# Third attention stage: eight scores, one turn of maxima, two evictions and the input rounding in other slots

## Chip, cores and metric

One core of one Trainium2 chip. The metric is the device time of the whole program in microseconds, as the median of several runs; lower is better.

## What is computed

Three attention layers and a feed-forward layer, one after another, over 128 sequences of 128 tokens with 256 channels (fp32):

```python
x = _L0_xattn_ref(x, ctx_1024, L0_mask, wq, wk, wv, gamma, beta)   # grouped convolutions, 8 heads, layer norm
...
attn1 = _mha(x, x, x, look_ahead_mask, ...);            out1 = _layernorm(x + attn1, ln1_g, ln1_b)
attn2 = _mha(enc_output, enc_output, out1, padding_mask, ...)
out2 = _layernorm(out1 + attn2, ln2_g, ln2_b)
ffn = relu(out2 @ ffn_w1 + ffn_b1) @ ffn_w2 + ffn_b2;   return _layernorm(out2 + ffn, ln3_g, ln3_b)

def _mha(v, k, q, mask, ...):                            # 16 heads of depth 16
    logits = einsum("bhqd,bhkd->bhqk", qh, kh) / sqrt(depth) + mask * -1e9
    out = einsum("bhqk,bhkd->bhqd", softmax(logits), vh)
    return out @ wo + bo
```

The change is in the layer `attn2` and the layer norm behind it: the third stage.

## The kernel before

The program has four stages. `attention` builds the first three (`phase` 0, 1, 2) and `feed_forward` the last; `run` plays one stage and lets the prologue of the next run beside its tail. The third stage (`phase == 2`) works on 32 units of four sequences (512 tokens). Each engine has a program of its own (`tensor_program`, `scalar_program`, `vector_program`, `gpsimd_program`, and `sync_program` for the DMA queue of SyncE), and each walks through the same 16 slots for each unit, in order. What an engine does in a slot, and in which order, is written out by hand in `PLANS[2]` (lines 97 to 118); engines meet only through semaphores, so an engine can run ahead of another until a wait stops it. An instruction behind a waiting one on the same engine waits with it.

Several units are in work at once. In slot i of unit t:

- **Attend**: TensorE (PE) multiplies keys by queries for chunk i of unit t (`attend_step`, L910, operands of 102 rows with mask and row maximum stacked on), ScalarE (ACT) takes the exponential (`exp_step`, L1048), and after every four chunks PE multiplies by the values (`pv_tile`, L924), ACT copies the heads out (`heads_copy`, L1053).
- **Scores** of the next unit (`score_step`, L878): PE computes the logits once more without maxima, VectorE (DVE) takes their row maxima (`max_of`, L1198). Two PSUM banks alternate, so score i waits for the maximum of score i-2. `score=[...]` gives the slot for each of the 16 scores of a unit, counted from the slot 0 of the unit before (17 is slot 1 of its own unit). When eight maxima are there, GpSimd (POOL) splits them (`split_max`), PE turns them (`max_turn`, work item `'max'`, half 0 or 1), ACT evicts them (L1036) and issues the DMA that writes them into the stack (L1038); attend 0 and attend 8 wait for these DMAs.
- **Projections and values** of units further ahead (`'project'` of unit t+2, `'values'` of unit t+1, L839, L860). ACT evicts (L1021, L1027); a projection is then split in three bf16 parts by POOL (`first_rest`, L1357), DVE (`mid_part`, L1239), POOL (`low_part`, L1363), and SP's DMAs (L684) write the parts into the stack that scores and attends read, 6 for the query side and 6 for the key side of half a unit.
- **Finish** of each of the four sequences j of a unit, at 4j plus the number in `steps` or `dve_steps`: turn the heads (L935), reciprocal and merge on DVE (L1251, L1260), turn the merged heads (L942), evict (ACT L1059) and take the low part (DVE `low`, L1182), output projection (L952), add the residual (DVE L1273), `stats`, `moments`, `epsilon` (L1278, L1282, L1287), the power -1/2 on POOL (`power`, L1394), normalise (DVE L1244), the affine step on POOL (L1407, L1409), and the turn to columns (`'turn_y'`, PE L963, ACT L1071).
- **Input of unit t+3**, in `split_slot`: ACT rounds x and the context (`round_x`, two of L1087), then DVE takes the rest of the context (`rest_of_c`, L1177) and POOL the rest of x (`rest_of_x`, L1343); both wait for the same semaphore, `x_hi`, which the second L1087 raises.

`dve_steps` gives (slot, position): position 0 stands ahead of the slot's maxima, 1 and 2 behind them (in this stage nothing stands between 1 and 2). Behind these come `normalise`, `mid_part` and `rest_of_c`. On POOL a slot's order is `split_max`, `power`, `first_rest`, `low_part`, affine, `rest_of_x`.

The work list also sets the banks: `WorkBanks` gives item n of the list bank n % 2, and an item waits for the eviction of the item two places ahead of it (`free`).

Of the kernel before, what the change touches and what calls it, by code (L numbers as in the profile page):

```python
# [54 lines left out]
        score=[3, 4, 5, 7, 7, 8, 10, 10, 11, 12, 12, 13, 14, 15, 16, 18],  # L55
        pv_lag=2,
        steps={'turn': 6, 'normalise': 10},
        dve_steps={'recip': (6, 2), 'merge': (7, 2), 'stats': (9, 0), 'moments': (9, 1)},
        pe_masks=(4, 12, 14),
        split_lag=0,  # L60
        pool_steps={'add': (7, 1), 'power': (8, 1)},
        work=[((0,), 'values', 1, 0),
              ((2,), 'values', 1, 1),
              ((4,), 'max', 0, 1),
              ((5,), 'turn_y', -1, 2),
              ((6, 7), 'project', 2, 0),
              ((8,), 'turn_y', -1, 3),
              ((10,), 'project', 2, 1),
              ((12,), 'max', 1, 0),
              ((12,), 'turn_y', 0, 0),  # L70
              ((15,), 'turn_y', 0, 1)],
        split_slot=14,
    ),
    dict(
        score=[4, 4, 6, 8, 8, 9, 11, 12, 12, 13, 13, 14, 15, 15, 17, 18],
        pv_lag=2,
        steps={'turn': 6, 'turn_merged': 7, 'output': 8, 'normalise': 10},
        dve_steps={'recip': (6, 2), 'merge': (6, 2), 'add': (8, 2), 'stats': (9, 0), 'moments': (9, 1)},
        pe_masks=(),
        split_lag=0,  # L80
        pool_steps={'power': (9, 0)},
        work=[((0,), 'turn_y', -1, 1),
              ((2,), 'values', 1, 0),
              ((3, 4), 'project', 2, 0),
              ((4,), 'max', 0, 1),
              ((5, 6), 'values', 1, 1),
              ((7,), 'project', 2, 1),
              ((8,), 'turn_y', -1, 2),
              ((9,), 'project', 2, 2),
              ((11,), 'turn_y', -1, 3),  # L90
# [3 lines left out]
        split_slot=15,  # L94
        bias_slot=3,
    ),
    dict(
        score=[3, 3, 5, 5, 6, 7, 8, 8, 10, 10, 12, 13, 13, 14, 15, 17],
        pv_lag=1,
        steps={'turn': 5, 'turn_merged': 7, 'output': 8, 'normalise': 9},  # L100
        dve_steps={'recip': (5, 2), 'merge': (5, 2), 'low': (7, 0), 'add': (8, 1), 'stats': (8, 1), 'moments': (8, 1), 'epsilon': (9, 0)},
        pe_masks=(),
        split_lag=0,
        pool_steps={'power': (9, 2)},
        work=[((0,), 'turn_y', -1, 1),
              ((0,), 'values', 1, 0),
              ((1,), 'values', 1, 1),
              ((3,), 'max', 0, 1),
              ((4, 5), 'project', 2, 0),
              ((5,), 'turn_y', -1, 2),  # L110
              ((7,), 'project', 2, 1),
# [2 lines left out]
              ((10,), 'max', 1, 0),  # L114
              ((11,), 'project', 2, 3),
              ((15,), 'turn_y', 0, 0)],
        split_slot=13,
    ),
)

# [1672 lines left out]
```

## Time and profile before

| | |
|---|---|
| median of 3 runs | 4401.99 us (4399.11 to 4402.87) |
| the profiled execution: its time, its span | 4393.49 us, 4391.7 us |
| PE busy, share of the span | 4098.9 us, 93% |
| DVE | 3555.6 us, 81% |
| ACT | 3132.4 us, 71% |
| POOL | 2890.5 us, 66% |
| mean rate of DMA | 139 GB/s |

The profile follows one execution; it was shorter than the runs' median, so differences are taken within it and then set against the median. The third stage at its full pace lies between about 2724 and 3590 us. A row of a timeline gives start, duration, engine, line, operation, output and inputs, the number of like instructions merged into the row, and in brackets the idle time ahead of it with what ended it. PEld is the loading of weights, which comes ahead of each matmul. In what follows "att8" is the attend of slot 8, "sc11" score 11, "tm" the turn of merged heads, and (0,1) is sequence 1 of the unit in whose slots we are, (-1,3) sequence 3 of the unit before.

### The profile page before, as it was taken

What the parts mean: (1) busy time and instruction counts of PE and PEld (TensorE: products, weight loads), DVE (VectorE), ACT (ScalarE), POOL (GpSimd) and SP (SyncE); (2) the same over time, 40 slices, a digit from 0 to 9 for tenths busy, and PEclk for the clock granted to TensorE, in tenths of its full rate; (3) what the DMA queues carried; (4) which work ended last, traced back from release to release, by engine and by line L of the source; (5) the groups of instructions that cost most, each with busy time, mean ns of one, the idle gap of its engine ahead of it and who ended that gap; (6) DMA issues with size and microseconds to landing.
All of it is one profiled execution on the core that took longest, in us unless ns stands there. A gap on an engine that the chain in (4) does not pass through costs nothing. (4 is left out here: it accounts for less than half of the span.)

```text
span 4391.7 us, 129316 instructions
## 1 busy us (share of the span) xinstructions
PE 4098.9 (93%) x46152; PEld 3365.3 (77%) x46152; DVE 3555.6 (81%) x13895; ACT 3132.4 (71%) x6279; POOL 2890.5 (66%) x4576
## 2 busy tenths in 40 slices
PE   7999999999999979999999987999999997999999
PEld 5777777777777757777777766888888876999998
DVE  7999999999999969999999985787787885555555
ACT  5777777777777758888888875777777775545453
POOL 4777777777777747777777765777777762444444
PEclk8999999999999989999999999999999999999999
DMA  5444444444444456666666656778888862122221
GB/s 134 125 125 121 126 122 124 125 123 127 120 126 124 118 109 155 173 161 174 161 173 169 165 139 163 195 197 203 194 197 204 192 173 97 66 72 73 73 73 53
DMA packets 813639, 608.75 MB, mean 139 GB/s; under 512 B 61592, under 2 KB 751304, under 8 KB 813000
## 3 DMA queue, kind: packets, MB, share of 16 engines
q1 hardware_dynamic: 800952, 594.90, 51.6%
q8 instruction: 370, 6.06, 0.6%
q10 hardware_dynamic: 12048, 5.58, 0.6%
q14 instruction: 269, 2.20, 0.2%
HBM read 175.66 MB, written 117.54 MB: 67 GB/s over the span
## 5 line engine op out<-in xcount | busy, mean ns | idle before, releaser
L1207 DVE CUSTOM_DVE_ANT_0 l_junk<-bank,mask 128x256 bf16<-128x256 f32 x2048 | 775.5, 416 | 36.5 <-PE bank L878 21.0
L1048 ACT ACTIVATE mha_probs<-bank 128x512 f32<-128x512 f32 x1024 | 603.7, 600 | 265.9 <-DVE bank L1222 146.5
L1048 ACT ACTIVATE l_probs<-bank 128x512 f32<-128x512 f32 x1024 | 600.7, 593 | 159.5 <-DVE bank L1222 148.6
L1222 DVE TENSOR_TENSOR bank<-bank,mask0t 128x512 f32<-128x512 f32 x832 | 572.2, 688 | 5.5 <-PE bank L910 3.1
L1207 DVE CUSTOM_DVE_ANT_0 mha_junk<-bank,mask 128x128 bf16<-128x128 f32 x2048 | 462.0, 284 | 31.6 <-PE bank L878 31.4
L878 PE MATMUL bank<-mha_stack 96*128 96x128 bf16 (+1 forms) x4096 | 364.5, 220 | 79.3 <-DVE mha_max_parts L1207 47.8
L1630 ACT ACTIVATE ffn_hidden<-ffn_h,ffn_b_s 128x512 f32<-128x512 f32 x256 | 176.6, 690 | 353.0 <-PE ffn_h L1576 342.3
L910 PE MATMUL bank<-mha_stack 99*128 99x128 bf16 (+1 forms) x4096 | 396.6, 220 | 16.7 <-DMA mha_stack<-mha_max_rows 11.9
L910 PE MATMUL bank<-l_stack 99*128 99x128 bf16 x4096 | 402.1, 220 | 7.5 <-ACT l_probs L1048 3.4
L878 PE MATMUL bank<-l_stack 96*128 96x256 bf16 x2048 | 374.9, 274 | 31.6 <-DVE l_max_parts L1207 24.9
L1222 DVE TENSOR_TENSOR bank<-bank,mask1t 128x512 f32<-128x512 f32 x512 | 354.4, 693 | 61.5 <-PE bank L910 58.5
L1590 PEld LDWEIGHTS ffn_o<-ffn_w_parts,ffn_hidden_parts 128*128 128x128 f32 x3072 | 384.9, 191 | 13.0 <-DVE ffn_w_parts L1701 3.5
L1647 DVE TENSOR_TENSOR ffn_hidden_parts<-ffn_hidden,ffn_hidden_parts 128x512 fp32r<-128x512 f32 x256 | 175.8, 687 | 268.0 <-ACT ffn_hidden_parts L1630 268.0
L1590 PE MATMUL ffn_o<-ffn_w_parts,ffn_hidden_parts 128*128 128x256 f32 x3072 | 388.0, 283 | 3.0 <-DVE ffn_w_parts L1701 3.0
L1576 PE MATMUL ffn_h<-ffn_x_parts,ffn_w_parts 128*128 128x512 f32 x1536 | 373.3, 392 | 11.9 <-DVE ffn_x_parts L1642 11.9
L910 PEld LDWEIGHTS bank<-l_stack 99*128 99x128 bf16 x4096 | 279.6, 98 | 126.0 <-issue 83.4
L878 PEld LDWEIGHTS bank<-mha_stack 96*128 96x128 bf16 (+1 forms) x4096 | 248.8, 98 | 150.1 <-DVE mha_max_parts L1207 60.1
L1363 POOL TENSOR_TENSOR mha_parts<-mha_yproj,mha_parts 128x512 bf16<-128x512 f32 x252 | 292.7, 1161 | 106.3 <-DVE mha_parts L1239 54.4
L1357 POOL TENSOR_TENSOR mha_yproj<-mha_yproj,mha_parts 128x512 f32<-128x512 f32 x252 | 293.4, 1164 | 101.0 <-ACT mha_parts L1021 100.9
L1198 DVE TENSOR_REDUCE mha_max_parts<-bank 128x4 f32<-128x512 f32 x512 | 335.8, 682 | 23.6 <-PE bank L878 22.9
L910 PEld LDWEIGHTS bank<-mha_stack 99*128 99x128 bf16 (+1 forms) x4096 | 286.9, 98 | 70.8 <-DMA mha_stack<-mha_max_rows 18.3
L1714 POOL TENSOR_TENSOR ffn_rstd<-ffn_moments,minus_half 128x1 f32<-128x1 f32 x128 | 116.6, 911 | 336.8 <-DVE ffn_moments L1667 336.8
(198 smaller groups left out, 11375.1 us busy)
## 6 DMA issues: line engine op xcount, KB each, us to landing
mha_stack<-mha_parts SPq DMA_DIRECT2D x1530, 128.0 KB, 3.2
l_stack<-l_parts SPq DMA_DIRECT2D x1024, 64.0 KB
l_stack<-l_parts SPq DMA_DIRECT2D x256, 128.0 KB
rows_o<-mha_resid SPq DMA_DIRECT2D x64, 512.0 KB, 3.3
cols_o<-mha_y_t SPq DMA_DIRECT2D x64, 512.0 KB, 2.9
l_x_pad<-in_x SPq DMA_DIRECT2D x64, 256.0 KB, 3.4
l_c_pad<-in_ctx SPq DMA_DIRECT2D x64, 256.0 KB, 3.1
l_resid<-in_x_t SPq DMA_DIRECT2D x64, 256.0 KB, 3.1
```

Source lines behind the costliest of these rows:

```text
L878: mm = nc.tensor.matmul(sbank[i % 2][:, s * KEYS:(s + 1) * KEYS], stack[0:SCORED, u.par, place(0, h), j * P:(j + 1) * P], stack[0:SCORED, ...
L910: mm = nc.tensor.matmul(tbank[i % 2][:, s * P:(s + 1) * P], stack[0:STACKED, u.par, place(1, h), key:key + P], stack[0:STACKED, u.par, pla ...
L1048: nc.scalar.activation(probs[:, i % RING, :], tbank[i % 2][:, :], ACT.Exp).then_inc(att_exp, 1)
L1198: nc.vector.tensor_reduce(max_parts[:, j, 0, col:col + SH * GROUPS - 1:GROUPS], sbank[i % 2][:, :].rearrange("p (s k) -> p s k", s=SH), op ...
L1207: ins = nc.vector.tensor_tensor_reduce(out=junk[:, i % 2, cols], in0=sbank[i % 2][:, cols], in1=mask, scale=1.0, scalar=LOWEST, op0=ALU.ad ...
L1222: nc.vector.tensor_tensor(bank_, bank_, mask.unsqueeze(1).to_broadcast([P, 4, P]), ALU.add).then_inc(att_masked, 1)
L1357: nc.gpsimd.tensor_tensor(rest, rest, parts[u.par][:, i, HI, :], ALU.subtract).then_inc(rest_step, 1)
L1363: nc.gpsimd.tensor_tensor(parts[u.par][:, i, LO, :], rest, parts[u.par][:, i, MID, :], ALU.subtract).then_inc(split_done, 1)
L1576: mm = nc.tensor.matmul(hbank[f % 4][:, :].rearrange("p (b s) -> p b s", b=TILES), w1_parts[:, a, kt, f * P:(f + 1) * P], block_of(x_parts ...
L1590: mm = nc.tensor.matmul(obank[j][:, 0:L], hidden_parts[:, u.par, b, f, j * P:(j + 1) * P], w2_parts[:, a, f, :], start=(f == 0 and i == 0) ...
L1630: last = nc.scalar.activation(out, hbank[f % 4][:, :], ACT.Relu, bias=c["ffn_b1_s"][:, f:f + 1])
L1647: nc.vector.tensor_tensor(hidden_parts[:, u.par, 1, f, :], hidden[:, f % 2, :], hidden_parts[:, u.par, 0, f, :], ALU.subtract).then_inc(h_ ...
```

## The change

Only the plan of the third stage is changed:

```diff
-        score=[3, 3, 5, 5, 6, 7, 8, 8, 10, 10, 12, 13, 13, 14, 15, 17],
+        score=[3, 3, 5, 5, 6, 7, 8, 8, 9, 10, 10, 12, 14, 15, 16, 17],
...
-        dve_steps={'recip': (5, 2), 'merge': (5, 2), 'low': (7, 0), 'add': (8, 1), 'stats': (8, 1), 'moments': (8, 1), 'epsilon': (9, 0)},
+        dve_steps={'recip': (5, 1), 'merge': (5, 2), 'low': (7, 1), 'add': (8, 1), 'stats': (8, 2), 'moments': (8, 2), 'epsilon': (8, 2)},
...
-        pool_steps={'power': (9, 2)},
-        work=[((0,), 'turn_y', -1, 1),
-              ((0,), 'values', 1, 0),
+        pool_steps={'power': (8, 2)},
+        work=[((0,), 'values', 1, 0),
+              ((0,), 'turn_y', -1, 1),
               ((1,), 'values', 1, 1),
-              ((3,), 'max', 0, 1),
+              ((4,), 'max', 0, 1),
...
-        split_slot=13,
+        split_slot=15,
```

Scores 8 to 14 are spread (8 alone in slot 9; 9 and 10 in slot 10; 11 in slot 12; none in 13; 12 in 14; 13 in 15; 14 in slot 0 of the next unit); the maxima's second half is turned in slot 4 in place of 3; the values go ahead of the turn in slot 0, which swaps the banks of the two; `low` goes behind the slot's maxima; `epsilon` and `power` go from the head of the next slot to the end of the slot of `moments`; the input's rounding and both its rests go from slot 13 to slot 15. No instruction is added or removed.

## Rows read from the trace of the kernel before

**Rows 1.** Busy time in a stretch: us, PE, PEld, DVE, ACT, POOL busy, PEclk, DMA share, GB/s

```profile
3350.00:3500.00 150.00, 144.66 (x1828) 122.98 (x1828) 121.19 (x268) 116.33 (x232) 107.38 (x127) 1.00 0.82 198
```

**Rows 2.** Groups by line and form, 2750 to 3550 us: busy, mean ns | idle before

```profile
L1198 DVE TENSOR_REDUCE mha_max_parts<-bank 128x4 f32<-128x512 f32 x429 | 281.4, 682 | 5.7 <-PE bank L878 5.0 <-issue 0.6
```

**Rows 3.** Timeline of PE, one unit: att0, sc0 and sc1, att8, next att0

```profile
2932.88 0.39 PE L910 MATMUL bank<-mha_stack 102*128 102x128 bf16 x4
...
2939.41 0.61 PE L878 MATMUL bank<-mha_stack 99*128 99x128 bf16 x8
...
2948.04 0.39 PE L910 MATMUL bank<-mha_stack 102*128 102x128 bf16 x4
...
2962.74 0.39 PE L910 MATMUL bank<-mha_stack 102*128 102x128 bf16 x4
```

**Rows 4.** Timeline of PEld in the same unit: sc7, output (0,1), sc13, tm (0,2)

```profile
2949.73 0.23 PEld L878 LDWEIGHTS bank<-mha_stack 99*128 99x128 bf16 x4 [0.15 <-DVE mha_max_parts L1198]
...
2958.00 0.77 PEld L952 LDWEIGHTS bank<-mha_w_parts,mha_merged_t_parts 128*128 128x128 f32 x6 [0.45 <-DVE mha_merged_t_parts L1182]
...
2961.24 0.23 PEld L878 LDWEIGHTS bank<-mha_stack 99*128 99x128 bf16 x4 [0.88 <-DVE mha_max_parts L1198]
...
2962.46 0.20 PEld L942 LDWEIGHTS bank<-ident,mha_merged 128*128 128x128 f32 x2 [0.24 <-DVE mha_merged L1260]
```

**Rows 5.** Timeline of DVE in the same unit

```profile
2946.63 0.95 DVE L1244 TENSOR_SCALAR mha_z<-mha_z,mha_moments,mha_rstd 128x256 f32<-128x256 f32 x1
...
2954.46 1.24 DVE L1244 TENSOR_SCALAR mha_z<-mha_z,mha_moments,mha_rstd 128x256 f32<-128x256 f32 x1 [0.53 <-POOL mha_rstd L1394]
...
2959.11 0.42 DVE L1273 TENSOR_TENSOR mha_z<-bank,mha_resid 128x256 f32<-128x256 f32 x1 [0.57 <-PE bank L952]
...
2960.51 1.27 DVE L1198 TENSOR_REDUCE mha_max_parts<-bank 128x4 f32<-128x512 f32 x2
...
2961.98 0.42 DVE L1260 TENSOR_TENSOR mha_merged<-bank,mha_recips 128x256 f32<-128x256 f32 x1
```

**Rows 6.** Timeline of POOL in the same unit

```profile
2946.27 1.16 POOL L1357 TENSOR_TENSOR mha_yproj<-mha_yproj,mha_parts 128x512 f32<-128x512 f32 x1 [0.77 <-ACT mha_parts L1021]
...
2960.61 1.16 POOL L1363 TENSOR_TENSOR mha_parts<-mha_yproj,mha_parts 128x512 bf16<-128x512 f32 x1 [0.63 <-DVE mha_parts L1239]
```

**Rows 7.** Timeline of ACT in the same unit: rounding; exp0, heads' copy

```profile
2959.75 1.05 ACT L1087 ACTIVATE mha_x_rounded<-mha_xin 128x1024 fp32r<-128x1024 f32 x1
2960.70 1.05 ACT L1087 ACTIVATE mha_c_odd<-mha_cin 128x1024 fp32r<-128x1024 f32 x1
...
2963.91 0.60 ACT L1048 ACTIVATE mha_probs<-bank 128x512 f32<-128x512 f32 x1
2964.38 0.61 ACT L1053 ACTIVATE mha_heads_out<-bank 128x512 f32<-128x512 f32 x1
```

**Rows 8.** Timelines of DVE and POOL in the stage's prologue

```profile
2655.76 1.23 DVE L1177 TENSOR_TENSOR mha_c_odd<-mha_cin,mha_c_odd 128x1024 fp32r<-128x1024 f32 x1 [2.50 <-ACT mha_c_odd L1087]
...
2655.81 3.39 POOL L1343 TENSOR_TENSOR mha_xin<-mha_xin,mha_x_rounded 128x1024 fp32r<-128x1024 f32 x1 [1.29 <-ACT mha_c_odd L1087]
```

**Rows 9.** Single lines, whole span: duration ns min/median/max, first and last start

```profile
L1343 POOL TENSOR_TENSOR mha_xin<-mha_xin,mha_x_rounded x64: 2340/2384/3386, 1578.7 to 3563.2; 128x1024 fp32r<-128x1024 f32 x64
...
L1287 DVE TENSOR_SCALAR mha_moments<-mha_moments x128: 143/153/155, 2713.3 to 3645.9; 128x1 f32<-128x1 f32 x128
```

**Rows 10.** Timelines of SP's queue and of PE: stack fills, and a score behind them

```profile
2953.94 12.01 SPq L684 DMA_DIRECT2D mha_stack<-mha_parts  x12
...
3103.43 11.76 SPq L684 DMA_DIRECT2D mha_stack<-mha_parts  x12
...
3119.24 0.62 PE L878 MATMUL bank<-mha_stack 99*128 99x128 bf16 x8 [0.30 <-DMA mha_stack<-mha_parts]
```

**Rows 11.** Second stage: issue of a maxima DMA, and the attend that waits for it

```profile
1720.25 0.75 ACTq L1038 DMA_DIRECT2D mha_stack<-mha_max_rows  x1
...
1724.43 0.40 PE L910 MATMUL bank<-mha_stack 99*128 99x128 bf16 x4 [0.64 <-DMA mha_stack<-mha_max_rows]
```

## The prediction

> **What bounds the kernel now.** I read the stretches first: in the third stage at full pace PE is busy 144.7 of every 150 us and DVE, ACT and POOL 121, 116 and 107 [rows 1], so PE sets the pace and what can be gained is what stops PE. Then the groups: 429 maxima in 800 us are 26.8 units, 29.84 us for each [rows 2]; the timeline of PE says the same, att0 to att0 in 29.86 us [rows 3]. Then PEld in one unit, since a stopped PE shows first in the weights that can't be loaded. There are four stops: 0.15 us ahead of sc7, 0.45 ahead of the output of (0,1), 0.88 ahead of sc13 and 0.24 ahead of tm (0,2) [rows 4], 1.72 us per unit, and each is ended by DVE. DVE is not full; it does things in an order that makes PE wait. The largest shows why: out (0,1) frees the add at 2959.11, and add, stats, moments, the middle part and epsilon stand ahead of the maxima of sc11 and sc12 (2960.51), for the first of which sc13 waits; reciprocal and merge (2961.98) come behind those maxima, and tm waits for them [rows 5]. The unit repeats 29 times from 2724 to 3590 us, so 0.3 us per unit is 8.8 us, 0.2% of the time, which is about what a measurement of this kernel can tell from no change.
>
> **Part by part, per unit, walked along PE from att8 with the spacings of the same timelines.** All of it lies on PE's path unless said.
>
> Slot 8: `low` (0,0) goes behind the maximum of sc5, which is so done 0.4 us sooner; sc7 loses its 0.15 [rows 4]: -0.15. The output of (0,0) stays covered: low then ends near 2949.7, and the output starts near 2949.95. Without that cover the output waits, at most the 0.7 us of one maximum.
>
> Slot 9 takes in sc8, one score being 0.21 (from 0.61 for two with 0.2 of pipeline drain [rows 3]): +0.21. Epsilon and power of (0,0) now stand ahead of normalise by a slot, so its 0.53 us of wait and its 1.24 us behind POOL's operation [rows 5] shrink by about 1 us. That is DVE's time: it lets the maxima of sc9 and sc10 and the low part of (0,1) come 0.6 to 1 us sooner, and the output of (0,1) loses its 0.45 [rows 4]: -0.45. The next thing that could hold it is pv(0,2), which waits for ACT, some 0.05 later than now.
>
> Slot 13 loses both its scores, slot 14 and 15 get one each for one, slot 0 gets sc14. Sc12 and sc13 now need maxima that were taken before or right behind sc11, so 0.88 goes [rows 4]; with the two scores leaving slot 13 (-0.55), this is -1.43, and sc14's 0.21 comes back in slot 0.
>
> Slot 15: tm (0,2) is what is late next. Its chain starts at the output of (0,1), now 0.4 to 0.45 sooner, so add at about 2958.65; 1.40 us later (the distance from add to maxima [rows 5]) plus 0.1 for epsilon's new place DVE is free; the two maxima no longer stand there, so reciprocal begins near 2960.15, merge ends near 2960.85, and tm starts at 2960.9, against 2962.46. PE would be there at 2960.25. So its wait grows from 0.24 to 0.65: +0.4.
>
> Slot 0: sc14 needs the maximum of sc12, which stands behind normalise (0,1). Power now goes ahead of the low part on POOL, whose end stays near 2961.8 [rows 6]; normalise will find that running. Where DVE's normalise met such a POOL operation it took 0.95 us, ending 0.15 behind it [rows 5, 6]. So the maximum ends near 2962.6 and sc14 waits 0.1: +0.1.
>
> Rounding in slot 15: ACT's two operations, 1.9 us together [rows 7], now come behind tm, its eviction and the eviction of turn_y0: about 2962.4 to 2964.4. Exp0 and the heads' copy (0.47 apart [rows 7]) and the first values' eviction queue behind, to 2965.8. Values 1 now shares the bank with values 0 and waits for that eviction; PE would be there at 2965.6: +0.2. Below, this can be nothing; above, 0.7, if the swap also meets a late exp0. I take 0.2, the nearer by those rows.
>
> Both rests wait for the same x_hi at 2964.4, and both read SBUF. The trace has this once: released together, DVE began at 2655.76 and took 1.23, POOL at 2655.81 and took 3.39 [rows 8], where 2.38 is its median [rows 9]. So DVE goes first, the maximum of sc14 ends near 2966.2, sc15's near 2968.0, merge (-1,3) near 2968.7, just in time for tm (-1,3) at 2968.8: 0. POOL's rest ends near 2967.9; projection 0 needs it at 2970.6, 2.7 us later. The next load of the context waits for DVE's rest but stands some 10 us further back in SP's queue: 0.
>
> Maxima in slot 4: the turn moves from slot 3 to 4 on PE (0), and its DMA is issued near 2971.4, behind the heads' copy, where ACT would idle. Att8 needs it near 2976.8, 5.4 us later; in the second stage issue to attend took 4.2 [rows 11]. Covered by 1.2 us; if not, att8 waits for the difference.
>
> `recip`, `stats` and `moments` change their position and not their order: 0.
>
> Sum: -0.15 + 0.21 - 0.45 - 1.43 + 0.21 + 0.4 + 0.1 + 0.2 = -0.91, and -0.1 for switches between kinds of matmul which I can't resolve: -1.0 us per unit. My spacings are good to 0.3.
>
> Against it stand SP's fills. The last six for a half are released by the low part's end (2961.77 [rows 6]) and end at 2965.95 [rows 10]; sc0 needs them. It comes 7.5 us after the release now (2939.41 plus a period [rows 3]), and 6.4 after the change, as the release stays. One unit already waits: its fills were all issued at 3115.19, and sc0 came at 3119.24 [rows 10], 4.05 later; the usual unit has 3.3 now and will have 2.3. So the cost lies between nothing (the last fill lands in under 2.3) and 1.0 (it lands just under 3.3; later can't be the rule, since the other units of that stretch don't wait). I take 0.2, nearer to those units than to the one.
>
> Forecast: -0.8 us x 29 = -23 us. The profiled execution would go from 4393.5 to about 4370; the median of the runs is 8.5 above that execution, and I carry this over: **4379 us**.
>
> **Where a rule bears on two of these terms.** The Trainium skill, "SBUF — State Buffer", section "SBUF: two separate sides", has one port pair that VectorE and GpSimd take exclusively, whichever starts first, the other blocking fully; by it the 0.05 us of [rows 8] decide between 4379 and the second rival's 4437, and the trace agrees so far as the one that began later did block. The Trainium skill, "Vector Engine (DVE) Microarchitecture Reference", section 5.1, gives tensor_scalar in SBUF a mode with both ports when the dimension is even, or odd and equal on both sides; for a single element that would make epsilon wait for POOL, and the sum would be the first rival's 4387 in place of 4379; no trace so far shows it.
>
> **The rivals.** *First: epsilon blocks.* In slot 0 epsilon (-1,2) now runs while POOL's rest of x does (2967.3; POOL ends 2967.9). Epsilon has always taken 143 to 155 ns [rows 9], but its neighbours in the trace never overlap POOL, so nothing excludes that it waits like normalise did. Then sc15's maximum, merge (-1,3) and tm slip by 0.5 us: -1.0 + 0.5, with the fills now relaxed, 29 x -0.5 = -14.5: 4387.
>
> *Second, the other side: POOL gets ahead of DVE at x_hi.* Then rest_of_c waits for POOL's 2.38 us [rows 9], and the maxima of sc14 and sc15, add, stats and merge (-1,3) all stand behind it on DVE. Tm (-1,3) comes 2.2 us late, each unit: -1.0 + 2.2 = +1.2, 29 times: +35, 4437. It decides as soon as the delay passes 1 us. For it: only one clean case shows the order, by 0.05 us. Against: that case is the same pair of instructions.
>
> *Third: the fills bind.* If most land just under 3.3 us, sc0 waits 0.8 to 1.0 per unit and -1.0 is left at 0 to -0.2: 4396 to 4402. For it: the wait at 3119.24. Against: it is the only one between 2750 and 3550 us that waits.
>
> **How the numbers follow.** Forecast 0.5, epsilon 0.2, POOL first 0.15, fills 0.15. The forecast's own range is -0.4 to -1.3 us per unit: 4364 to 4390. The range that should hold reaches over epsilon and the fills and leaves out POOL first and a little more: 4364 to 4402. Faster by over 0.2% (under 4393): 0.475 + 0.16 + 0.03, about 0.66. Within 0.2%: 0.025 + 0.04 + 0.105 + 0.015, about 0.19. Slower: 0.15.
>
> **What would show it.** Right: no stop of PEld ahead of sc7, sc12, sc13 and the output (0,1); a stop of about 0.65 at tm (0,2) and 0.2 at values 1, behind ACT's first eviction; POOL's L1343 at about 3.4 in every unit, DVE's L1177 at 1.22; a period near 29.0. Epsilon right: L1287 at 0.5 to 0.7 once per unit. POOL first: L1177 over 3 us and a stop of 2 us at tm (-1,3). Fills: stops ahead of sc0 put down to the DMA. The forecast is wrong if the period does not fall below 29.5, or if a stop stands where I have none.

## The result, and the profile after

The changed kernel takes 4387.7 us in the median of 8 runs (4380.31 to 4391.49) against 4402.3 (4396.4 to 4407.8) for the kernel before on the same chip: a ratio of 0.9967, interval [0.9958, 0.9976], 14.6 us faster. The forecast was 4379 us, in a range of 4364 to 4402. Measured again beside two of the experiments:

> The changed kernel again, on the same chip as the two that follow: the period between 29.0 us where no score waits for the stack and 30.1 where one does, 29.4 to 29.5 in the mean, a ratio of 0.996 to 0.9975.

It was 4387.2 us against 4401.3, 0.9967 [0.9957, 0.9977], and 29.52 us per unit in the mean, just above what was expected.

The profiled execution took 4387.56 us, close to its median; that of before lay 8.8 us under its own. So the stage is compared by its period, and that by one mark of each unit: the turn of its second eight maxima (L887). Two of these turns, 24 units apart, from PE's timeline, first of the kernel before:

```profile
2790.25 0.29 PE L887 MATMUL bank<-identb,mha_max_parts 128*48 128x128 bf16 x2
...
3508.08 0.29 PE L887 MATMUL bank<-identb,mha_max_parts 128*48 128x128 bf16 x2
```

and of the changed kernel:

```profile
2798.10 0.29 PE L887 MATMUL bank<-identb,mha_max_parts 128*48 128x128 bf16 x2
...
3504.80 0.29 PE L887 MATMUL bank<-identb,mha_max_parts 128*48 128x128 bf16 x2
```

That is 29.91 us per unit before and 29.45 after (29.52 in the second profile of the same kernel). Before, nearly every unit took the shortest time of 29.84 to 29.90; after, the shortest is 29.02 and others take up to 30.13. So an undisturbed unit gains 0.83 us, and about half of that is given back in units that something holds up. In the mean of the two profiles (29.48) a unit gains 0.43 us; by 29 units that is 12 us, which agrees with the measured 14.6 within its interval of 10.6 to 18.5.

The groups of the changed kernel, 2750 to 3550 us (answers to [rows 2]: 434 maxima for 429), then the busy time of the stretch of [rows 1]:

```profile
L1198 DVE TENSOR_REDUCE mha_max_parts<-bank 128x4 f32<-128x512 f32 x434 | 285.4, 683 | 32.6 <-PE bank L878 32.0 <-issue 0.3
```

```profile
3350.00:3500.00 150.00, 145.42 (x1845) 124.60 (x1843) 122.32 (x267) 117.17 (x235) 110.09 (x127) 1.00 0.83 200
```

PEld's timeline in the changed kernel, from sc8 to sc0 of the unit behind it (answers to [rows 4]):

```profile
2955.01 0.23 PEld L878 LDWEIGHTS bank<-mha_stack 99*128 99x128 bf16 x4 [0.73 <-DMA mha_stack<-mha_parts]
...
2963.26 0.42 PEld L935 LDWEIGHTS bank<-ident,mha_heads_out 128*128 128x128 f32 x4 [0.61 <-ACT mha_heads_out L1053]
2965.03 0.20 PEld L942 LDWEIGHTS bank<-ident,mha_merged 128*128 128x128 f32 x2 [0.22 <-DVE mha_merged L1260]
2966.69 0.23 PEld L878 LDWEIGHTS bank<-mha_stack 99*128 99x128 bf16 x4 [0.28 <-DVE mha_max_parts L1198]
2969.99 0.19 PEld L860 LDWEIGHTS bank<-mha_wv_parts,mha_x_rounded 128*128 128x128 f32 x1 [0.21 <-ACT mha_vals L1027]
2972.77 0.45 PEld L878 LDWEIGHTS bank<-mha_stack 99*128 99x128 bf16 x8 [0.37 <-DMA mha_stack<-mha_parts]
```

The stops at sc7, at the output of (0,1) and at sc13 are gone. In their place stand sc8's wait for the stack's DMA, one of 0.61 at turn (0,2), 0.22 at tm (0,2), 0.28 at sc14, 0.21 at values 1, and sc0's wait for the DMA. The waits over 2750 to 3550 us (sum in us, count, longest):

```profile
PE bank L935 <- DVE mha_z L1273: 12.9, 27, 0.8
PEld bank L878 <- DMA mha_stack<-mha_parts: 10.4, 21, 1.1
PEld bank L910 <- DMA mha_stack<-mha_max_rows: 0.8, 3, 0.3
```

Of the first, 0.48 a unit, PE's own record says what PEld's row does not: turn (0,2) waits for the **add of (0,1)** on DVE, not for ACT. The second, scores that wait for fills, occurred once in the kernel before ([rows 10]). Row by row, 13 of these 21 waits (7.5 us) stand at sc8 and 8 (2.9 us) at sc0; in the second profile it is 13 (6.7 us) and 13 (7.6 us), 14.4 us in all. DVE and POOL at the two rests and at epsilon, then at a normalise, from their timelines, and the two lines over 2750 to 3550 us (ns, minimum/median/maximum):

```profile
2938.78 1.23 DVE L1177 TENSOR_TENSOR mha_xin<-mha_cin,mha_x_rounded 128x1024 fp32r<-128x1024 f32 x1 [0.95 <-ACT mha_x_rounded L1087]
2938.83 3.42 POOL L1343 TENSOR_TENSOR mha_xin<-mha_xin,mha_x_rounded 128x1024 fp32r<-128x1024 f32 x1 [0.89 <-ACT mha_x_rounded L1087]
2941.65 0.15 DVE L1287 TENSOR_SCALAR mha_moments<-mha_moments 128x1 f32<-128x1 f32 x1
...
2964.89 1.14 DVE L1244 TENSOR_SCALAR mha_z<-mha_z,mha_moments,mha_rstd 128x256 f32<-128x256 f32 x1
...
L1177 DVE TENSOR_TENSOR mha_c_odd<-mha_cin,mha_c_odd x13: 1224/1226/1228, 2792.0 to 3498.7; 128x1024 fp32r<-128x1024 f32 x13
L1343 POOL TENSOR_TENSOR mha_xin<-mha_xin,mha_x_rounded x27: 3422/3429/3437, 2762.3 to 3527.8; 128x1024 fp32r<-128x1024 f32 x27
```

### The profile page after: what moved, and what is told of

Its sections match the earlier page's. It is cut to its first block and busy times, and to the rows that moved or that the text cites. A ratio compares the mean times of both kernels' runs of the same rounds, so it can differ in the third digit from the quotient of the medians.

```text
span 4385.8 us, 129316 instructions
## 1 busy us (share of the span) xinstructions
PE 4095.8 (93%) x46152; PEld 3368.5 (77%) x46152; DVE 3559.1 (81%) x13895; ACT 3128.0 (71%) x6279; POOL 2905.4 (66%) x4576
## 5 line engine op out<-in xcount | busy, mean ns | idle before, releaser
L910 PE MATMUL bank<-mha_stack 99*128 99x128 bf16 (+1 forms) x4096 | 397.0, 221 | 22.2 <-DMA mha_stack<-mha_max_rows 14.4
L1576 PEld LDWEIGHTS ffn_h<-ffn_x_parts,ffn_w_parts 128*128 128x128 f32 x1536 | 281.5, 189 | 66.9 <-issue 13.4
```

Of the source, the lines that this page charges most:

```text
L910: mm = nc.tensor.matmul(tbank[i % 2][:, s * P:(s + 1) * P], stack[0:STACKED, u.par, place(1, h), key:key + P], stack[0:STACKED, u.par, pla ...
L1576: mm = nc.tensor.matmul(hbank[f % 4][:, :].rearrange("p (b s) -> p b s", b=TILES), w1_parts[:, a, kt, f * P:(f + 1) * P], block_of(x_parts ...
```

## Experiments

The theory after this reading: the new order is worth 0.83 us per unit, and fills of the stack that land too late for sc8 and sc0 give half of it back. "Mean period" is taken between the same two turns as above, "shortest" is the shortest of the 24 periods; the ratio is against the kernel before on the same chip.

| run | ratio, interval | mean period | shortest |
|---|---|---|---|
| before | | 29.91 | 29.84 |
| changed kernel, two profiles (ratio of the second measurement) | 0.9967 [0.9957, 0.9977] | 29.45, 29.52 | 29.02 |
| a_resid | 0.9963 [0.9951, 0.9976] | 29.20 | 29.02 |
| i_lolast | 0.9947 [0.9934, 0.9959] | 29.12 | 29.01 |
| b_score8 | 0.9968 [0.9956, 0.9979] | 29.50 | 29.41 |
| c_split13 | 1.0009 [1.0000, 1.0018] | 29.96 | 29.90 |
| d_scores | 1.0042 [1.0028, 1.0056] | 30.57 | 30.49 |
| f_split15 | 1.0048 [1.0034, 1.0061] | 30.69 | 30.60 |
| g_oldpos | 0.9977 [0.9968, 0.9986] | 29.54 | 29.47 |
| h_values | 0.9972 [0.9961, 0.9982] | 29.61 | 29.22 |
| e_early | 0.9987 [0.9978, 0.9996] | 29.72 | 29.63 |
| j_sc11 | 0.9998 [0.9989, 1.0007] | 29.94 | 29.83 |
| k_max3 | one run, 4388.4 against 4400.0 | 29.50 | 29.13 |

Differences of the mean period by 29 units agree with the ratios to within 5 us, about the half-width of a ratio's interval: d_scores +19 us by the one and +18 by the other, i_lolast -23 and -23, a_resid -21 and -16.

### a_resid: the residual's load between the two sides of the fills

```diff
-                fill_stack(t.plus(2), 0)
-            if not conv and exists(t.plus(1), N):
-                load_resid(t.plus(1))
+                fill_side(sp, t.plus(2), 0, 0)
+                if phase == 2 and t.number() not in (-1,) and exists(t.plus(1), N):
+                    load_resid(t.plus(1))
+                fill_side(sp, t.plus(2), 0, 1)
...
```

> The changed kernel with one DMA issued earlier: the residual's load stands between the query side and the key side of the first half's fills, in place of behind both. SP waits there anyway, so each fill of the key side of the first half is unmoved and all 12 fills of the second half are issued about 0.65 us sooner (the residual's issue takes 0.61 us). Theory (the second half's fills, landing late at score 8 in slot 9, give back part of the gain): the waits of PEld at scores for the stack's DMA, 10.4 us in 21 places between 2750 and 3550 us in the changed kernel, fall by half or more, score 0's stay, and the time falls by 4 to 9 us against the changed kernel, to a ratio of 0.9945 to 0.996 against the kernel before. Rival (the fills are late because the transfers are slow under the DMA load, whenever they are issued): the waits at score 8 stay within 2 us of 10.4 and the ratio stays at 0.9967.

SP's queue, first in the changed kernel, then in this run:

```profile
2957.61 13.02 SPq L684 DMA_DIRECT2D mha_stack<-mha_parts  x12
2970.67 0.62 SPq L729 DMA_DIRECT2D mha_resid<-rows_o  x1
...
2971.71 8.84 SPq L684 DMA_DIRECT2D mha_stack<-mha_parts  x12
```

```profile
2957.84 3.92 SPq L684 DMA_DIRECT2D mha_stack<-mha_parts  x6
2961.80 0.62 SPq L729 DMA_DIRECT2D mha_resid<-rows_o  x1
2965.41 4.78 SPq L684 DMA_DIRECT2D mha_stack<-mha_parts  x6
...
2970.78 8.67 SPq L684 DMA_DIRECT2D mha_stack<-mha_parts  x12
```

Its waits for the fills:

```profile
PEld bank L878 <- DMA mha_stack<-mha_parts: 5.9, 12, 1.0
```

From 10.4 us (14.4 in the second profile) to 5.9, and all 12 that are left stand at sc0: one load of 0.62 us out of the way, and sc8 never waits. The mean period falls by 0.24 to 0.32, 7 to 9 us. The trace bears the theory out, though against 10.4 the waits fall by a little less than the half that was expected. The time does not show it: the ratio of 0.9963 lies just above the expected range, and its interval holds 0.9967 too.

### i_lolast: the key side's fills released by the middle part

As a_resid, and in `fill_side`:

```diff
-        wait(eng, split_done, projected(u, GROUPS * (side + 1) - 1))
-        for s, part, sides in FILLS:
+        last = GROUPS * (side + 1) - 1
+        wait(eng, mid_done if phase == 2 else split_done, projected(u, last))
+        for s, part, sides in sorted(FILLS, key=lambda fill: phase == 2 and fill[1] == LO):
             if sides[-1] == side:
+                if phase == 2 and part == LO:
+                    wait(eng, split_done, projected(u, last))
```

> The changed kernel with the residual's load between the sides (as in a_resid), and with the key side's fills of a half no longer held for the last low part as a whole: the DMAs of the first and middle parts wait for DVE's middle part alone, and only the low part's one DMA, now the last of the six, waits for POOL. Nothing on PE, ACT, DVE or POOL is changed. Theory (in the changed kernel the fills are released by the last low part and then take SP 4.6 us, too late for score 0 and score 8): the 12 waits that a_resid still has at score 0 go, no score waits for the stack's DMA, the mean period is the shortest one, 29.0 to 29.1 us in place of 29.45, so 10 to 13 us less than the changed kernel, a ratio of 0.993 to 0.995. Rival (the transfers land late because the DMA engines are loaded, and earlier issues land no sooner): waits at score 0 stay at 4 us or more between 2750 and 3550 us, the mean period at 29.2 or above.

The two turns, and the waits for the fills:

```profile
2794.31 0.29 PE L887 MATMUL bank<-identb,mha_max_parts 128*48 128x128 bf16 x2
...
3493.16 0.29 PE L887 MATMUL bank<-identb,mha_max_parts 128*48 128x128 bf16 x2
```

```profile
PEld bank L878 <- DMA mha_stack<-mha_parts: 3.0, 6, 0.7
```

4376.7 us, 10.5 less than the changed kernel on the same chip and faster than both kernels. Nothing on the computing engines differs, only when SP issues: that is what late fills cost. Six waits at sc0 remain, so "no score waits" was too much; what makes these six is not shown.

### b_score8: the scores from 8 to 11 as before

```diff
-        score=[3, 3, 5, 5, 6, 7, 8, 8, 9, 10, 10, 12, 14, 15, 16, 17],
+        score=[3, 3, 5, 5, 6, 7, 8, 8, 10, 10, 12, 13, 14, 15, 16, 17],
```

> The changed kernel with scores 8, 10 and 11 in the slots they had before (10, 12, 13) and 12 to 14 where the change puts them. Theory (score 8 in slot 9 meets the second half's fills): no wait for the stack's DMA at score 8, the period at 29.05 us in nearly every unit unless a stop returns at sc11 in slot 13; 0.4 us per unit less than the changed kernel, so 8 to 12 us, a ratio of 0.994 to 0.995. Rival (the spread of the scores from slot 9 on is what removed the stops): stops of 0.3 to 0.9 us return at sc11 or at the output of (0,1) and the ratio goes to 0.998 or above.

No wait for the fills is left, and nothing is gained: the shortest period is 29.41 and the ratio 0.9968, between the ranges of theory and rival. The rival's stop is there, at sc13, behind the maximum of sc11 in slot 13 (PEld):

```profile
2960.37 0.23 PEld L878 LDWEIGHTS bank<-mha_stack 99*128 99x128 bf16 x4 [0.58 <-DVE mha_max_parts L1198]
```

The new slots of sc8, sc10 and sc11 cost as much in fills as they give in front of sc13.

### c_split13 and d_scores: the rounding left in slot 13

```diff
-        split_slot=15,
+        split_slot=13,
```

> The changed kernel with the rounding of the input and both its rests back in slot 13. Theory (the rounding's move gives nothing per unit, and it is what makes the stage's prologue 4 to 5 us longer): the first turn of maxima of the third stage comes 3 to 5 us sooner than in the changed kernel, POOL's L1343 is back near 2.4 us, values 1 no longer waits (0.2 us per unit), the ratio falls to 0.994 to 0.996. Rival (the rounding in slot 13 is what kept DVE and ACT from serving slots 13 to 15): the stops at sc12 to sc14 come back, 0.5 us or more per unit, and the ratio rises to 0.999 or more.

d_scores is the kernel before with the new list of scores:

```diff
-        score=[3, 3, 5, 5, 6, 7, 8, 8, 10, 10, 12, 13, 13, 14, 15, 17],
+        score=[3, 3, 5, 5, 6, 7, 8, 8, 9, 10, 10, 12, 14, 15, 16, 17],
```

> The kernel before with the new list of scores alone. Theory (the list gives most of the gain): the stop of 0.88 us at sc13 goes, those at sc7 (0.15) and at the output of (0,1) (0.45) stay, some of the rest is given back at score 8's fills: 0.2 to 0.5 us per unit, a ratio of 0.9965 to 0.999. Rival (the places of low, epsilon, power and of the rounding give the gain, and the list alone only moves the maxima in front of other waits): no gain or a loss, a ratio of 1.000 to 1.004.

Both theories fell, and both rivals came out in the main. Scores alone make the kernel slower by 18 us, and the changed kernel without the rounding's move is no faster than before. Two waits come in, in every unit. One that nobody named: an attend waits for an exponential. In c_split13, ACT, then PE at att0 of the next unit, then the sum of these waits in d_scores:

```profile
2963.44 1.05 ACT L1087 ACTIVATE mha_x_rounded<-mha_xin 128x1024 fp32r<-128x1024 f32 x1
2964.39 1.05 ACT L1087 ACTIVATE mha_c_odd<-mha_cin 128x1024 fp32r<-128x1024 f32 x1
2965.34 1.07 ACT L1048 ACTIVATE mha_probs<-bank 128x512 f32<-128x512 f32 x2
...
2966.07 0.38 PE L910 MATMUL bank<-mha_stack 102*128 102x128 bf16 x4 [0.52 <-ACT mha_probs L1048]
```

```profile
PE bank L910 <- ACT mha_probs L1048: 17.0, 26, 0.7
```

The other is of the kind that the rivals named, at sc14: DVE's rest of the context, in this order, stands ahead of the maximum of sc12, for which sc14 waits. DVE's rest and PEld at sc14 in c_split13, then PEld at sc14 in d_scores:

```profile
2966.04 1.21 DVE L1177 TENSOR_TENSOR mha_c_odd<-mha_cin,mha_c_odd 128x1024 fp32r<-128x1024 f32 x1
...
2967.91 0.23 PEld L878 LDWEIGHTS bank<-mha_stack 99*128 99x128 bf16 x4 [0.56 <-DVE mha_max_parts L1198]
```

```profile
2943.66 0.23 PEld L878 LDWEIGHTS bank<-mha_stack 99*128 99x128 bf16 x4 [0.86 <-DVE mha_max_parts L1198]
```

In the changed kernel, with the rest in slot 15 behind that maximum, this stop is 0.28.

The kernel before has no attend that waits so. As I read it, the scores in slot 13 and the stop behind them gave ACT the time for its 1.9 us of rounding. With the scores gone PE reaches att0 while the exponentials of slots 14 and 15 still stand behind the rounding. Of the prologue, which c_split13 expected to be shorter, nothing can be said: the first turn of maxima lies at 2679 to 2687 us in the profiles, in no order by kernel.

### f_split15: the rounding alone in slot 15

```diff
-        split_slot=13,
+        split_slot=15,
```

This is against the kernel before.

> The kernel before with the rounding and its rests in slot 15 and nothing else changed. Theory (the rounding gives nothing by itself; it has to move only because with the scores gone from slot 13 the exponentials of slots 13 and 14 come late behind it, 0.5 us per unit at the attends in c_split13 and 0.7 in d_scores): the stops at sc13 and at the output of (0,1) stay, the period is 29.8 to 30.1 us, the ratio 0.999 to 1.003. Rival (the rounding in slot 13 is itself what costs, and its move is the whole gain, as c_split13 could also be read): the period falls to 29.5 or below, the ratio to 0.997 or below.

Slower by 21 us, more than the theory's range, and the rival fell too. PEld at values 1:

```profile
2950.80 1.47 PEld L860 LDWEIGHTS bank<-mha_wv_parts,mha_c_odd 128*128 128x128 f32 x12 [0.73 <-ACT mha_y_t L1071]
```

Here values 1 has the bank of turn_y, whose eviction queues on ACT behind the rounding; the stops at sc13 and the output (0,1) stay (0.88 and 0.44), as the theory had it.

### h_values: turn_y ahead of the values again

```diff
-        work=[((0,), 'values', 1, 0),
-              ((0,), 'turn_y', -1, 1),
+        work=[((0,), 'turn_y', -1, 1),
+              ((0,), 'values', 1, 0),
```

> The changed kernel with the turn of y ahead of the values in slot 0, as before, which also swaps the banks back. Theory (the swap only adds the wait of 0.2 us at values 1): that wait goes and no other comes, the shortest period is 28.8 to 28.9 us, the ratio 0.9945 to 0.9965. Rival (with the turn first PE waits for normalise (-1,1) or for the bank, as the 0.2 us per unit ahead of L963 in the kernel before): a stop of 0.2 us or more at the turn of y, the shortest period at 29.05 or above, the ratio 0.9965 or above.

```profile
2966.75 0.19 PEld L860 LDWEIGHTS bank<-mha_wv_parts,mha_x_rounded 128*128 128x128 f32 x1 [0.46 <-ACT mha_y_t L1071]
```

The stop is at values 1 and grows from 0.21 to 0.46; the shortest period rises by 0.20. With the rounding in slot 15 the swap is a gain by the period; the ratio of 0.9972 against 0.9967 does not tell the two apart.

### g_oldpos: the positions on DVE and POOL as before

```diff
-        dve_steps={'recip': (5, 1), 'merge': (5, 2), 'low': (7, 1), 'add': (8, 1), 'stats': (8, 2), 'moments': (8, 2), 'epsilon': (8, 2)},
+        dve_steps={'recip': (5, 2), 'merge': (5, 2), 'low': (7, 0), 'add': (8, 1), 'stats': (8, 1), 'moments': (8, 1), 'epsilon': (9, 0)},
...
-        pool_steps={'power': (8, 2)},
+        pool_steps={'power': (9, 2)},
```

> The changed kernel with low, epsilon, power, stats, moments and reciprocal where they were before. Theory (low behind the maximum of sc5 gives 0.15 us at sc7, epsilon and power a slot sooner give 0.45 us at the output of (0,1)): these two stops return, the shortest period goes from 29.05 to 29.4 to 29.7 us, and since the low parts of POOL come sooner and PE later, the waits for the stack's DMA go; ratio 0.997 to 1.000. Rival (the positions do nothing, the scores and the rounding are all): the shortest period stays at 29.05 and, with the fills sooner, the ratio is 0.993 to 0.9955.

The shortest period rises by 0.45, as the theory had it, but not by its two stops: the one at sc7 does not return, the one at the output of (0,1) only by half, and the larger is at sc14 (PEld):

```profile
2959.51 0.77 PEld L952 LDWEIGHTS bank<-mha_w_parts,mha_merged_t_parts 128*128 128x128 f32 x6 [0.24 <-DVE mha_merged_t_parts L1182]
...
2964.89 0.23 PEld L878 LDWEIGHTS bank<-mha_stack 99*128 99x128 bf16 x4 [0.73 <-DVE mha_max_parts L1198]
```

The waits for the fills go (0.7 us in 800), with sc8 still in slot 9. So in the mean the positions are worth only 0.02 to 0.1 us: what they gain, the fills take.

### e_early and j_sc11: the stop at turn (0,2)

e_early is a_resid with the four steps of sequence 1 ahead of the maximum in slot 12; j_sc11 is i_lolast with score 11 in slot 13 and `recip` and `merge` of sequence 2 ahead of its maximum (`of`: the entry of `dve_steps` for one sequence).

```diff
+        of={('dve_steps', 1): {'add': (8, 0), 'stats': (8, 0), 'moments': (8, 0), 'epsilon': (8, 0)}}, split_slot=15,
```

> The changed kernel with the residual's load between the sides of the fills (as in a_resid) and with add, stats, moments and epsilon of sequence 1 ahead of the maximum of sc11 in slot 12, in place of behind it. Theory (the stop of 0.47 to 0.61 us at turn (0,2) is the add of (0,1), which stands behind that maximum of 0.69 us on DVE): the stop falls below 0.15 us, the shortest period goes from 29.05 to 28.4 to 28.7 us; the fills are then up to 0.5 us later against the scores, so their waits grow and the mean period is 28.7 to 29.0; ratio 0.991 to 0.995. Rival (turn (0,2) waits for ACT's copy of the heads, as the row of PEld names it, or the maximum of sc11 becomes the next wait at sc13): the shortest period stays within 0.1 of 29.05.

```diff
-        score=[3, 3, 5, 5, 6, 7, 8, 8, 9, 10, 10, 12, 14, 15, 16, 17],
+        score=[3, 3, 5, 5, 6, 7, 8, 8, 9, 10, 10, 13, 14, 15, 16, 17],
...
+        of={('dve_steps', 2): {'recip': (5, 0), 'merge': (5, 0)}}, split_slot=15,
```

> As i_lolast, with score 11 in slot 13 in place of 12, and reciprocal and merge of sequence 2 ahead of its maximum. Theory (the stop of 0.47 us at turn (0,2) is the way from the output of (0,1) over DVE's add back to PE, and e_early did not shorten it since the add did not wait for the maximum; only work of PE between the two can cover it): one score, 0.22 us, stands between them now, the stop falls to 0.25, the shortest period to 28.8 us, unless sc13 waits for the later maximum of sc11. Rival (any delay of that maximum is paid in full at sc13 or at the merged heads): the shortest period rises to 29.2 us or more.

e_early, DVE's add and PEld's turn (0,2) and tm (0,2); then j_sc11, turn (0,2) and sc13:

```profile
2962.13 0.42 DVE L1273 TENSOR_TENSOR mha_z<-bank,mha_resid 128x256 f32<-128x256 f32 x1 [1.69 <-PE bank L952]
...
2962.67 0.42 PEld L935 LDWEIGHTS bank<-ident,mha_heads_out 128*128 128x128 f32 x4 [0.61 <-ACT mha_heads_out L1053]
...
2965.05 0.20 PEld L942 LDWEIGHTS bank<-ident,mha_merged 128*128 128x128 f32 x2 [0.57 <-DVE mha_merged L1260]
```

```profile
2963.56 0.42 PEld L935 LDWEIGHTS bank<-ident,mha_heads_out 128*128 128x128 f32 x4 [0.39 <-ACT mha_heads_out L1053]
2965.92 0.23 PEld L878 LDWEIGHTS bank<-mha_stack 99*128 99x128 bf16 x4 [1.20 <-DVE mha_max_parts L1198]
```

In e_early the stop stays 0.61 though DVE idles 1.69 us ahead of the add: it is the way from PE's output over the add back to PE, and only PE's own work can cover it. The maximum, now behind, is paid for at tm. In j_sc11 one score between the two takes the 0.22 off as expected, and the later maximum costs 1.2 at sc13. So e_early's theory fell, and its period rose by 0.6 where its rival had no change; in j_sc11 the rival was right. The order of the changed kernel around slot 13 is better than the two tried here.

### k_max3: the second half's maxima turned in slot 3

```diff
-              ((4,), 'max', 0, 1),
+              ((3,), 'max', 0, 1),
```

> The changed kernel with the second half's maxima turned in slot 3 again. Theory (the turn has to be later because POOL's split of these maxima now stands behind the 3.4 us of L1343 and ends at 2943.28 in the unit shown, when PE comes to the end of slot 3 at 2943.2): a stop of 0.1 to 0.4 us at the turn L887 in each unit, ended by POOL, the shortest period at 29.1 to 29.4 us, and the three small waits of attend 8 for the maxima's DMA go. Rival (the move to slot 4 changes nothing, as the prediction had it): no stop at the turn, the shortest period at 29.0 to 29.1.

```profile
PE bank L887 <- POOL mha_max_parts L1372: 0.8, 5, 0.2
```

The shortest period rises by 0.11; the stop by POOL shows in 5 units of 27 only, and att8's three waits for this DMA go. The mean period of 29.50 is that of the changed kernel. So it is at most a small effect in the theory's direction, from one run, and the stop by POOL does not account for it.

## Why the prediction was right, and where not

**The sum per undisturbed unit was right within its margin of 0.3**: -1.0 forecast, -0.83 measured (29.84 to 29.02 by the shortest periods). The stops that were to go went: sc7, output (0,1), sc13. New cost was to be 0.4 at tm, 0.1 at sc14 and 0.2 at values 1. Values 1 took 0.21. At sc14 0.28 is found, but PEld is idle for 0.21 behind each of the four multiplications by the values of a unit, in both kernels, so that 0.07 of it is new. Two of these gaps in the kernel before, ahead of turn_y and of sc6, which the prediction rightly did not count among its stops, and the row of turn (0,2) there:

```profile
2934.20 0.20 PEld L963 LDWEIGHTS bank<-ident,mha_z 128*128 128x128 f32 x2 [0.21 <-ACT mha_y_t L1071]
...
2949.36 0.23 PEld L878 LDWEIGHTS bank<-mha_stack 99*128 99x128 bf16 x4 [0.21 <-issue]
...
2959.65 0.42 PEld L935 LDWEIGHTS bank<-ident,mha_heads_out 128*128 128x128 f32 x4 [0.16 <-issue]
```

The chain that starts at the add cost 0.45 more at turn (0,2) (0.61 for 0.16) and nothing at tm (0.22 for 0.24): the size forecast, at another place. The part on slot 15 named tm as late next, but turn (0,2) stands two slots ahead of tm and waits for the same add (`z_done`, line 933). E_early shows that putting the add first on DVE does not shorten this stop. Taken together the stops come to -0.77, where the forecast had -0.78. The missing 0.17 lies among what these rows don't list, the scores' spacing (-0.55 and two times +0.21) and the switches (-0.1); in which, no run shows.

**The step that failed is "Slot 9 takes in sc8 ...: +0.21".** It counted PE's time and maxima, and no DMA. Sc8 is the first to read the second half of the stack. In the kernel before the last of its 12 fills was issued at 2946.47 (2937.77 + 8.70) and sc8 stood in slot 10, at 2953.24, 6.8 us later; in the changed kernel the last is issued at 2950.96 and PE is there at 2954.45, 3.5 later, and the fill lands at 2955.01. Counted from att0 of the unit (2932.88 before, 2935.57 after), sc8 comes 1.5 us sooner and the last issue 1.8 later. It takes both: with sc8 in slot 10 (b_score8) no score waits, and with the issue earlier (g_oldpos, a_resid) sc8 in slot 9 hardly waits or not at all. SP's fills of the second half and PE's sc8, first before, then after:

```profile
2937.77 8.70 SPq L684 DMA_DIRECT2D mha_stack<-mha_parts  x12
...
2953.24 0.61 PE L878 MATMUL bank<-mha_stack 99*128 99x128 bf16 x8
```

```profile
2941.88 9.08 SPq L684 DMA_DIRECT2D mha_stack<-mha_parts  x12
...
2955.01 0.40 PE L878 MATMUL bank<-mha_stack 99*128 99x128 bf16 x4 [0.56 <-DMA mha_stack<-mha_parts]
```

The paragraph on SP counted only sc0 and the first half. Its 0.2 per unit is about what sc0 cost (2.9 and 7.6 us in 27 units of the two profiles, 0.1 and 0.3 a unit); what it left out is sc8, 7.5 and 6.7 us, 0.28 and 0.25 a unit. By the periods 0.40 a unit is given back in place of 0.2. So the forecast was 9 us too fast for two reasons of about equal size, 0.2 a unit for sc8's fills and 0.17 for the sum. I_lolast takes most of the fills' cost out, 0.36 a unit (29.12 against 29.48, the mean of the two profiles) and 10.5 us. That its 4376.7 is so near the forecast's 4379 is luck: the forecast had 0.2 for waits of which i_lolast keeps 0.1, and a sum 0.17 too large.

By the signs that the prediction set itself it was only partly right: stops stand at turn (0,2) and sc8, where it had none, and the mean period of 29.45 and 29.52 lies at its limit of 29.5. (A slip without weight: 0.3 us by 29 units is 8.7 us, not 8.8.)

**A second step was short: "Power now goes ahead of the low part on POOL, whose end stays near 2961.8".** The low part of the last projection ended 0.97 us ahead of the next att0 before, and 0.59 behind it after; the forecast's own -0.8 would have put it at 0.2 ahead or so. Power waits for epsilon, and the low part stands behind power on POOL:

```profile
2964.09 0.66 POOL L1394 TENSOR_TENSOR mha_rstd<-mha_moments,minus_half 128x1 f32<-128x1 f32 x1 [0.90 <-DVE mha_moments L1287]
2964.73 1.16 POOL L1363 TENSOR_TENSOR mha_parts<-mha_yproj,mha_parts 128x512 bf16<-128x512 f32 x1
```

Its data were ready at 2964.35, behind the middle part. So 0.4 us of the delay of the key side's fills is power's, whose wait the prediction put in front of nothing; the rest of it is that the middle part itself comes later against att0.

**The shares of the parts were partly wrong, though their sum was not.** The rounding's move was costed at the 0.2 of values 1 and the spread of the scores at -1.43 and two times +0.21. Each alone is a loss: +0.66 us per unit for the scores without the rounding, +0.78 for the rounding without the rest. The prediction walked only the finished arrangement, where the exponentials and the maximum of sc12 are in time, and so didn't see that the rounding and its rest had to move. The swap of values and turn was given as a cost of 0.2 and saves 0.20. The positions were to give 0.15 and 0.45; taken back together they cost 0.45 in the shortest period, mostly at sc14. The maxima in slot 4 were 0 and give 0.1 in the shortest period and nothing in the mean; the cover of 1.2 us was thinner than said, as att8 waits for that DMA in three units, 0.8 us together.

**The rivals.** Epsilon did not block: it took its 0.15 us at 2941.65 while POOL's operation ran until 2942.25, and so in all 27 units. That the time measured is this rival's 4387 is chance. POOL did not get ahead at x_hi: DVE began 0.04 to 0.05 us sooner and took 1.22 to 1.23 in all 27, POOL 3.42 to 3.44. That agrees with the Trainium skill, "SBUF — State Buffer", section "SBUF: two separate sides", whichever starts first being served; the other waits. The prediction's reading of the Trainium skill, "Vector Engine (DVE) Microarchitecture Reference", section 5.1, by which epsilon would wait, does not hold here for one element per partition: 153 ns at the median, 155 at most. The third rival, the fills, is what happened, at a third to a half of its price, and more than half of it at sc8, a place that it didn't name.

## What to carry to other kernels

When a consumer is moved to an earlier slot, list everything that it is the first to read, DMAs too, and set its new place against the last issue of each: leaving that out is about half of the 9 us by which this forecast was too fast. Part of a schedule change may be there to keep another part from hurting, so price each part alone before calling it a gain. And a release on the last of three data parts holds the transfers of the other two as well; letting the first two go when their own data is ready, with one load moved out of the way, was worth more here than any reordering that was tried.

## What the runs showed of the hardware that was not expected

POOL's L1343 takes 2.38 us alone and 3.43 where DVE's L1177 of 1.23 runs beside it: 1.05 longer, most of DVE's time, in every unit; the prediction had this from a single pair of rows. Not expected was that DVE's epsilon of one element per partition runs through the same POOL operation at its usual 0.15, while a normalise of 256 elements that met POOL's low part (2964.89) took 1.14, as in [rows 5]. PEld is idle for at least 0.21 us behind every multiplication by the values, whatever the next load is and whatever the row names as its releaser; only time beyond that is a stop.
